# A decoder kernel: gated values in four parts, five masked pairs of heads, and another order of steps before the second attention

### What does this kernel compute?

```python
# first layer, own attention: 16 heads of 16 columns
gram_gate = sigmoid(mem_score * mem_scale)            # (heads, rows, 1)
k_enh = k + kv_gate * gram_gate * k_geo
v_enh = v + kv_gate * gram_gate * v_geo
scores = where(causal, einsum('bhtd,bhsd->bhts', q, k_enh) * SCALE, -inf)
x = x + einsum('bhts,bhsd->bhtd', softmax(scores), v_enh) @ out_w + out_b
x = x + cross_attention(layernorm(x), ctx)            # causal, 154 context rows
x = x + ffn(layernorm(x))
# second layer, attention without a mask
qkv = layernorm(x) @ w_in.T + b_in
x = x + softmax(q @ k.T / sqrt(d)) @ v @ w_out.T + b_out
x = x + wide_attention(layernorm(x), ctx)
x = x + experts(layernorm(x))
```

### What does the change do?

POOL gates the values no longer ahead of the plan: `gated_gpsimd` keeps one wait, and the four pairs of operations become pieces of the plan at entries 21 to 24 of the "first" entries, behind the cut of pair 0. PE's gate pieces 0 and 1 stand ahead of the plan in place of five fill matmuls, pieces 2 and 3 at entries 7 and 13, and the fills move. `selected` names pairs 1 to 5 where it named 1 to 6. Before the second attention DVE does its remainders 4 to 7 behind the doubling of the queries, POOL begins its own share behind that doubling, and PE runs nine fill matmuls there instead of five.

```diff
-                return self.tag == "own" and 0 < pair < PAIRS_OF_HEADS - 1
+                return self.tag == "own" and 0 < pair < PAIRS_OF_HEADS - 2
...
-                                          [(3 + 2 * n, ("late", "gates", n)) for n in range(4)] +
+                                          [(7, ("late", "gates", 2)), (13, ("late", "gates", 3))] + [(21 + n, ("late", "gated_values", n)) for n in range(4)] +
...
-                                          [(n, ("fill", 1)) for n in (*range(11, 20, 2), *range(24, 31, 2))]),
+                                          [(n, ("fill", 1)) for n in (1, 3, 5, 9, 11, 15, 17, 19, *range(24, 31, 2))]),
...
+                elif kind == "late" and key[0] == "gated_values":
+                    gate_values(key[1])
...
         def gated_gpsimd():
             pool.wait_ge(*at("values_copied", NT - 1))
-            by_head = lambda v: v.rearrange("p i (h d) -> p i h d", d=DH)
+
+        def gate_values(n):
+            two, by_head = slice(2 * n, 2 * n + 2), lambda v: v.rearrange("p i (h d) -> p i h d", d=DH)
             pool.wait_ge(*at("gate_ready"))
-            for i in range(0, NT, 2):
-                two = slice(i, i + 2)
-                pool_own(nc.gpsimd.tensor_tensor(by_head(v_geo)[:, two], by_head(v_geo)[:, two], spread(gate[:, two, :], 3, DH), ALU.mult))
-                nc.gpsimd.tensor_tensor(V_heads[:, two], V_heads[:, two], by_head(v_geo)[:, two], ALU.add).then_inc(*up("values_ready_own", i // 2))
-            pool.wait_ge(*at("values_ready_own", NT // 2 - 1))
+            pool_own(nc.gpsimd.tensor_tensor(by_head(v_geo)[:, two], by_head(v_geo)[:, two], spread(gate[:, two, :], 3, DH), ALU.mult))
+            nc.gpsimd.tensor_tensor(V_heads[:, two], V_heads[:, two], by_head(v_geo)[:, two], ALU.add).then_inc(*up("values_ready_own", n))
+            if n == 3:
+                pool.wait_ge(*at("values_ready_own", n))
...
             pe.wait_ge(*at("second_rest", 0))
-            busy_tensor(5, 0)
+            busy_tensor(9, 0)
...
         def second_vector():
-            for n, (name, k, half) in enumerate(second_units):
-                _, bias, cut, rest, parts = second_parts[name]
-                dve.wait_ge(*at("second_high", n))
-                nc.vector.scalar_tensor_tensor(out=raw_half(rest, k, half), in0=bank(n), scalar=resident[bias][:, k:k + 1],
-                                               in1=half_of(cut[:, parts[0]], k, half), op0=ALU.add, op1=ALU.subtract).then_inc(*up("second_rest", n))
-                if 0 < n <= 4:
-
-                    first_cut(n - 1)
-                    if n == 2:
-                        dve.wait_ge(*at("second_rest", "cut", n - 1))
-                        double_keys(nc.vector, k_cut, 0, "first_doubled", "k", 0)
-                    elif n == 4:
-                        dve.wait_ge(*at("second_rest", "cut", n - 1))
-                        double_queries(nc.vector, 0, "first_doubled", "q", 0)
+            for n in range(2):
+                second_rest(n)
+            for n in range(2):
+                first_cut(n)
+                second_rest(n + 2)
+            dve.wait_ge(*at("second_rest", "cut", 1))
+            double_keys(nc.vector, k_cut, 0, "first_doubled", "k", 0)
+            first_cut(2)
+            first_cut(3)
+            dve.wait_ge(*at("second_rest", "cut", 3))
+            double_queries(nc.vector, 0, "first_doubled", "q", 0)
+            for n in range(4, len(second_units)):
+                second_rest(n)
...
                 _, _, cut, rest, parts = second_parts[name]
+                pool.wait_ge(*at("first_doubled", "q", 0))
                 pool.wait_ge(*at("second_middle", n))
...
             gated_tensor()
-            heads_tensor(own_heads, gated_banks_free, 5)
+            gates_tensor(0)
+            gates_tensor(1)
+            heads_tensor(own_heads, gated_banks_free, 0)
```

More of the change, by code:

```diff
@@ L1576, in second_vector, with second_rest @@
         def second_vector():
-            for n, (name, k, half) in enumerate(second_units):
-                _, bias, cut, rest, parts = second_parts[name]
-                dve.wait_ge(*at("second_high", n))
-                nc.vector.scalar_tensor_tensor(out=raw_half(rest, k, half), in0=bank(n), scalar=resident[bias][:, k:k + 1],
-                                               in1=half_of(cut[:, parts[0]], k, half), op0=ALU.add, op1=ALU.subtract).then_inc(*up("second_rest", n))
-                if 0 < n <= 4:
-                    first_cut(n - 1)
-                    if n == 2:
-                        dve.wait_ge(*at("second_rest", "cut", n - 1))
-                        double_keys(nc.vector, k_cut, 0, "first_doubled", "k", 0)
-                    elif n == 4:
-                        dve.wait_ge(*at("second_rest", "cut", n - 1))
-                        double_queries(nc.vector, 0, "first_doubled", "q", 0)
+            for n in range(2):
[11 more added lines that the diff above has]
+                second_rest(n)
+        def second_rest(n):
+            name, k, half = second_units[n]
+            _, bias, cut, rest, parts = second_parts[name]
+            dve.wait_ge(*at("second_high", n))
+            nc.vector.scalar_tensor_tensor(out=raw_half(rest, k, half), in0=bank(n), scalar=resident[bias][:, k:k + 1],
+                                           in1=half_of(cut[:, parts[0]], k, half), op0=ALU.add, op1=ALU.subtract).then_inc(*up("second_rest", n))
         def first_cut(n):
```

### What does the profiler show before the change?

One profiled execution on the slowest core, in us unless ns is written; L12 is line 12 of the kernel. 1 busy time (PEld: TensorE's weight loads), 2 busy tenths in 40 slices (PEclk: granted clock), 3 DMA queues, 4 the chain that ended last, 5 costly groups with the idle time before them and its releaser, 6 DMA issues.

```text
span 3411.3 us, 46876 instructions
## 1 busy us (share of the span) xinstructions
PE 3206.3 (94%) x17648; PEld 1720.8 (50%) x17648; DVE 2320.6 (68%) x4331; ACT 1784.1 (52%) x2551; POOL 646.7 (19%) x1198
## 2 busy tenths in 40 slices
PE   4998989999999998999999998899999999899999
PEld 3544443368744543337864444333786444433477
DVE  4874588746685568865678557885667845788565
ACT  1464636653456454664345655466434555556632
POOL 0222010015123101002413220100240321020033
PEclk8999999999999999999999999999999999999999
DMA  3222011113121201202312120211231202021023
GB/s 136 39 39 44 1 29 29 20 42 116 44 48 35 39 1 29 39 11 63 108 36 51 26 39 1 38 29 34 61 104 41 39 16 39 1 43 33 10 83 95
DMA packets 118102, 147.74 MB, mean 43 GB/s; under 512 B 25384, under 2 KB 75920, under 8 KB 117596
## 3 DMA queue, kind: packets, MB, share of 16 engines
q1 hardware_dynamic: 117876, 144.74, 18.0%
HBM read 74.25 MB, written 4.46 MB: 23 GB/s over the span
## 4 chain that ended last, share of the span: by engine, by line
PE 51%; DVE 7%; ACT 4%; issue 2%; POOL 1%; SPq 1%; DMA 1%; DVEq 0%; ACTq 0%; POOLq 0%
PE psum L1870 13%; PE psum L691 9%; PE psum L657 7%; PE psum L629 7%; PE psum L981 4%; DVE small L779 2%; ACT work L739 1%; PE psum L483 1%; PE psum L920 1%; PE psum L700 1%; PE psum L464 1%; SPq L844 1%; PE psum L910 1%; PE psum L1696 1%; DVE work L1514 1%
## 5 line engine op out<-in xcount | busy, mean ns | idle before, releaser
L779 DVE TENSOR_REDUCE small<-psum 128x1 f32<-128x512 f32 (+6 forms) x1856 | 1138.7, 656 | 234.9 <-PE psum L629 200.0
L739 ACT ACTIVATE work<-psum 128x1024 f32<-128x1024 f32 (+5 forms) x1024 | 918.7, 934 | 436.5 <-PE psum L657 334.1
L629 PE MATMUL psum<-work 96*128 96x512 bf16 (+4 forms) x2688 | 664.5, 314 | 35.2 <-DMA work<-work 17.7
L1870 PE MATMUL psum<-rounded_work 128*128 128x512 f32 x2592 | 598.5, 392 | 9.9 <-DVE rounded_work L1956 6.5
L657 PE MATMUL psum<-work 99*128 99x512 bf16 (+4 forms) x2048 | 569.6, 361 | 6.1 <-ACT work L739 2.9
L691 PE MATMUL psum<-work 128*32 128x512 f32 (+4 forms) x4480 | 533.7, 529 | 12.9 <-POOL work L820 11.3
L1870 PEld LDWEIGHTS psum<-rounded_work 128*128 128x128 f32 x2592 | 487.3, 189 | 115.1 <-DVE rounded_work L1956 8.2
L629 PEld LDWEIGHTS psum<-work 96*128 96x128 bf16 x2688 | 239.0, 99 | 547.8 <-DVE small L779 321.1
L657 PEld LDWEIGHTS psum<-work 99*128 99x128 bf16 (+1 forms) x2048 | 180.3, 98 | 199.3 <-ACT work L739 60.8
L1971 ACT CAST rounded_work<-work 128x512 fp32r<-128x512 f32 x144 | 89.4, 621 | 344.0 <-DVE work L2012 321.6
L1407 PE MATMUL psum<-ident_bf 128*128 128x512 bf16 x800 | 204.2, 388 | 11.6 <-DVE work L1508 4.5
(11 more groups left out here) (297 smaller groups left out, 3808.2 us busy)
## 6 DMA issues: line engine op xcount, KB each, us to landing
work<-work SPq DMA_DIRECT2D x320, 192.0 KB, 4.3
work<-combine SPq DMA_DIRECT2D x64, 512.0 KB, 4.2
work<-in_w_gate SPq DMA_DIRECT2D x64, 128.0 KB, 3.6
work<-in_w_up SPq DMA_DIRECT2D x64, 128.0 KB, 3.5
work<-in_w_down SPq DMA_DIRECT2D x64, 128.0 KB, 3.9
work<-in_x SPq DMA_DIRECT2D x8, 512.0 KB, 5.5
out<-x SPq DMA_DIRECT2D x8, 512.0 KB, 2.9
work<-work SPq DMA_DIRECT2D x64, 28.9 KB, 2.0
```

The costliest lines, as they stand in the source:

```text
L629: ins = nc.tensor.matmul(dst[:, c * n:(c + 1) * n], A.q_pair[0:ROWS, slot, h, P * i:P * (i + 1)], A.k_of(pair, h)[0:ROWS, s0:s0 + n], star ...
L739: nc.scalar.activation(probs[0:size, n % 4, :, 0:P * many], banks(2 * (n % 2), 2)[0:size, :, 0:P * many], ACT.Exp, scale=DH ** -0.5).then_ ...
L779: nc.vector.tensor_reduce(tops[:, pair % 2, places[0]:places[-1] + 1:step], src, AX.X, ALU.max) \
L1870: ins = nc.tensor.matmul(dst, a_parts[i], b_parts[j], start=start and n == 0, stop=stop and n == 2, skip_group_check=True)
```

### What were the times without the change?

| what | before |
|---|---|
| median of three runs | 3414.33 us (3414.14 to 3417.99) |
| the profiled execution's own time / its span | 3412.52 us / 3411.3 us |
| busy share of the span | PE 94%, DVE 68%, ACT 52%, POOL 19% |
| mean granted clock of PE | 0.985 |
| PE waits at L708 ("top") for POOL L832 | 21.4 us in 16 waits, longest 3.5 us |
| PE waits at L629 ("first") for a DMA | 17.7 us in 16 waits, longest 2.7 us |
| PE waits at L691 ("value") for POOL L820 | 11.3 us in 4 waits, longest 2.8 us |

### What was predicted before the run?

PE was taken to set the time; three terms (2.2 plus 0.4, 2.8 and 1.5 us) summed to 6.9 us a batch, 28 us in four, cut to 26 for a next limit: 3388 us, between 3375 and 3402 us.

### What happened to the run time?

The kernel now needs 1.2% less time.

The changed kernel takes 3371.03 us (median of four runs, 3367.93 to 3377.88), against 3414.23 us before in the same comparison (3408.56 to 3417.99). The ratio is 0.9878, with a 95% interval of 0.9856 to 0.9900: 43 us faster, where 26 us were forecast. Both traces cover one execution each, with spans of 3411.3 and 3366.7 us, 44.6 us apart.

A forecast was written before the change was run, and what follows sets the result against it.

The forecast's parts named there:

- The three waits, and their order: PE waits in every batch: 3.10 us at pair 0's first turn, 2.83 us for pair 6's mask, 2.73 us for second-attention queries.
- new wait for the gated values: Own attention, gating moved behind the cut: none expected, since the gated values are first needed several us later.
- The clock: Pair 6, 4 us at granted clock 0.57 behind the mask wait: may give back up to 1.7 us, counted as 1.0.
- First term: Division of pair 0: cut can begin about 2.4 us earlier; counted 2.2 us, plus 0.4 us for fills leaving the front.
- Second term: Pair 6: 2.83 us mask wait goes, clock gives 1.0 us, mask matmuls on PE cost 0.9 us; net 2.8 us.
- Third term: Second attention: queries' last doubling copy comes some 1.8 us forward, ending a 2.73 us wait; counted 1.5 us.
- the crowding of the DMA: Second attention: keys, doubled later, may crowd the DMA, so 1.5 us was counted where the copy comes some 1.8 us forward.
- The 2 us taken off for a next limit: DVE's pace in first entries or ACT's in the last pair may catch some gain: 26 us counted of 28.
- The forecast slowdown: Moved gate pieces, thinner work: some 14 us more low clock a batch, costing 7 us, giving 3414 us; chance of slower 0.03.

### Why was the prediction right in direction and too small?

**Main cause.** PE lost time at three places in every batch, each a wait with a stretch at half clock beside it in nearly every batch: 3.0 to 3.5 us for POOL's first cut, 2.83 us for POOL's mask of pair 6, and 2.7 us for the queries of the second attention. The change ends all three waits, and the low clock there with them. Of 44.6 us between the two traces, 25.5 us are PE's idle time and 19.1 us are PE's busy time, which fell although 72 matmuls were added. Three kernels that each kept one part took 12.5 us (only the value gating moved behind the cut), 11.9 us (only the mask of pair 6 moved to PE) and 13.3 us (only the steps before the second attention) off about 3413.5 us. That is 37.7 us of the 43 us; in the trace the front saves 3.5 us more with the gate pieces and fills moved as well.

**The three waits, and their order.** Named rightly. POOL's cut starts 0.3 us after DVE's join began instead of 2.75 us, and the predicted 2.2 us of that wait is 2.4 us in the second batch (3.10 to 0.68 us) and 2.5 us on average. No new wait for the gated values appeared.

**The clock: the step that failed.** The forecast gave the clock 1.0 us a batch, at pair 6 only, and nothing at the first cut and before the second attention. In the kernel before, windows at these two show a granted clock of 0.51 (6 us ahead of the first cut), 0.70 (3.5 us behind it) and 0.72 (3.5 us behind the wait for the queries) in the second batch, and 1.00 after the change. PE's mean clock rose from 0.985 to 0.996, some 75 us less at 1.2 GHz. Behind the first cut, from the turn to the first score, PE took 15.4 us over four batches before and 12.1 us after; from the first entry to the first turn of the second attention it took 93.8 and 89.2 us. That is 8 us, most of it the clock, where the forecast has nothing; 4.1 us more were saved between the first entry and the first turn of the own attention beside the wait, where the low clock and the moved gate pieces act together. These are the larger part of the 17 us that the forecast fell short.

That the low clock has a price of its own is shown by fills alone. With only twelve fill matmuls added ahead of the second attention, so that PE stood idle no longer while the queries came as late as before, the low stretch was gone and the kernel took 4.1 us less; the trace has 3.7 us less between the first entry and the first turn. The Trainium skill, "TensorE: Matmul & The Clock Gate", section "What's actually happening", says that the clock is set by how busy the array has recently been, at 1.2 or 2.4 GHz; the fills that only kept PE busy agree with it.

**First term: 2.6 us a batch forecast** (2.2 us of wait and 0.4 us for the fills that leave the front), **about 4.7 us measured**: 4.4 us from the first entry to the first score, and 0.3 us as an earlier first entry. With only the gating moved the stage gave 3.5 us a batch: 2.3 to 2.8 us of wait, and 0.35 to 1.25 us between the turn and the first score, where the clock no longer fell. Moving the gate pieces and fills adds 0.9 us a batch there, mostly in the two batches in which the gating alone had left the clock low for 6.8 us ahead of the turn (1.55 and 1.28 us there, 0.21 and 0.43 us in the other two). Moved alone they made the kernel 6.9 us slower, since the later gate held POOL longer and PE waited 5.6 us.

**Second term: 2.8 us forecast, 2.9 us measured.** The forecast's parts, 2.83 us of wait and 1.0 us of clock less 0.9 us for the mask's matmuls, make 2.9 us. The sum came out nearly right, and partly by luck. In the batch in which the clock had stayed high behind the wait, the stage saved 2.4 us, so the mask's matmuls take 0.4 us in it (some of them lie ahead of it); in the other three, with 3.4 us of low clock, 2.9 to 3.1 us, so the clock gave 0.5 to 0.6 us in these traces. With 6.8 us of low clock, as other executions of the same code have it, the stage takes 1.5 to 2.0 us longer than at the high clock.

**Third term: 1.5 us forecast, 2.9 us measured.** The queries come 1.8 us earlier, as the copy's times said; the crowding of the DMA for which 0.3 us were taken off did not come. The other 1.2 us lie behind the first entry, mostly the clock, which the fills alone priced at 0.9 us. Half of the 1.8 us is the disturbed copy: with POOL merely held until the doubling was done, the copy took 0.42 instead of 1.38 us and the first entry came 1.0 us earlier. The Trainium skill, "Advanced Engine Details and Errata", section "Mode Summary", says that VectorE's second SBUF port is shared with GpSimd, so that GpSimd instructions and VectorE's two-port instructions block each other; the two times of the copy agree with it, though no trace here shows which ports an instruction used.

**The 2 us taken off for a next limit** were not needed: behind the first score, and behind the last value matmul of the own attention, the stages took as long as before, to within 1 us a batch. The forecast slowdown, a longer low clock from the moved gate pieces, did not come either: between the first entry and the first score the clock is high in all four batches.

**What stays open.** Of the 44.6 us between the traces about 4 us lie outside the three stages. 1.2 us are the earlier first entry of the own attention. 2.0 us lie behind the first turn of the second attention, in code that nothing changed, and are luck: up to the next batch that code takes 450.6 to 450.8 us where the clock stays high, 452.1 us with 3.4 us of low clock and 454.1 us with 6.8 us, and the two executions differ in where the clock fell (in the last batch it fell after the change alone, and cost 3.2 us). Why it falls there in one execution and not in another is not shown. How much of the 4.1 us ahead of the first turn is the clock, and how much the work moved out of the stage, was not separated.

### What carries over to other kernels?

Price a wait of a nearly always busy PE with the clock around it: read the granted clock in the microseconds ahead of and behind each wait, and count the low stretch as far as PE, not another engine, sets the pace there. Compare batches of one trace in which the clock fell with batches in which it did not: the difference is its price. An engine with little work can still set the time by the order of its queue: put what the next step waits for ahead of what is needed later. A rearrangement that lengthens another engine's queue can lose alone and gain beside the change that empties it, so time its parts alone and together.

### What did the hardware show that was not expected?

An idle time of about the same length does not always drop the clock. With 2.66 to 2.73 us idle ahead of the second attention, in the kernel before, it fell behind the wait in all four batches. With only the mask of pair 6 moved, in code that is the same there, PE was idle 2.65 to 2.68 us, and the clock fell in the fourth batch alone; the stage then took 23.2 us, against 22.5 us in the other three. The second batch of that kernel, with the window behind it:

```profile
1309.02 0.38 PE L629 MATMUL psum<-work 96*128 96x512 bf16 x1 [2.65 <-DMA work<-work]
```

```profile
1309.00:1312.50 3.50, 2.46 (x10) 1.00 0.88 184
```

With POOL held, PE was idle 1.68, 1.67, 1.72 and 1.74 us there, and the clock fell in the first and third batch only. What tells the cases apart, these runs do not show. So a single execution can gain or lose some microseconds by where the clock falls, in code that nobody touched.

Two engines that copy at the same time slowed each other by different amounts: DVE's bf16 copy of 1024 columns took 1.38 instead of 0.42 us, and the POOL subtraction beside it 1.55 us, where the next one of the same shape took 1.15 us.
